# Second attention: the last batch of exponentials stays in SBUF, eight load buffers, and the experts' first weights are loaded a stage later

## The diff under test

The last batch's eight chunks are written to a tile `held` in SBUF and are neither stored nor loaded. The context stage has eight load buffers in place of four. The load of the experts' W1 and b1 is issued at the start of the output stage by SP, not at the start of the context stage by ACT; its tiles are allocated after `held` is given back.

```diff
--- before.py
+++ after.py
@@ -1321,6 +1321,8 @@
         final = lambda b: isinstance(b, int) and b == NB - 1
         first = lambda b: isinstance(b, int) and b == 0
         back = lambda b, g, lag: not first(b) or g >= lag
+        in_held = lambda i: isinstance(i, int) and i >= (NB - 1) * PC
+        ex_of = lambda i, k: c.held[:, i - (NB - 1) * PC, :] if in_held(i) else ex[:, k, :]
 
         @block.sync
         def _(sp):
@@ -1341,6 +1343,7 @@
                                  nrow[64 + r * 8:64 + r * 8 + 8, half, :]).then_inc(rows_in[half], 16)
 
             def store(i, k):
+
                 sp.wait_ge(ex_out, i + 1)
                 sp.dma_start(c.ex_dram[ds(i, 1)].rearrange("a p n -> p (a n)"), ex[:, k, :])\
                     .then_inc(ex_stored[k], 16)
@@ -1366,7 +1369,7 @@
                             sp.wait_ge(b_done, b * PC + 4)
                             sp.sem_inc(stacks_free, 1)
                         load(b + 2, par, 0, rows)
-                    if back(b, g, 2):
+                    if back(b, g, 2) and (g < 2 or not final(b)):
                         store(i - 2, (g - 2) % 4)
                     if g == 1 and not first(b):
                         max_rows(b, par, 1)
@@ -1379,10 +1382,8 @@
                 body(turn * 2 + 2, 0, turn + 1)
             for b in range(NB - 3, NB):
                 body(b, b % 2, b // 2)
-            store(LAST - 1, 2)
-            store(LAST, 3)
             for k in range(4):
-                sp.wait_ge(ex_stored[k], 16 * NB * PC // 4)
+                sp.wait_ge(ex_stored[k], 16 * (NB - 1) * PC // 4)
 
         @block.gpsimd
         def _(pool):
@@ -1516,10 +1517,11 @@
 
             def line(i, k, ke, free):
                 dve.wait_ge(local_out, i + 1)
-                need(dve, summed, i - 3)
-                if free is not None:
-                    dve.wait_ge(ex_stored[ke], free)
-                dve.scalar_tensor_tensor(out=ex[:, ke, :], in0=pT[k][:, :, :].rearrange("p a n -> p (a n)"),
+                if not in_held(i):
+                    need(dve, summed, i - 3)
+                    if free is not None:
+                        dve.wait_ge(ex_stored[ke], free)
+                dve.scalar_tensor_tensor(out=ex_of(i, ke), in0=pT[k][:, :, :].rearrange("p a n -> p (a n)"),
                                          scalar=pla.start, in1=power[:, k, :], op0=ALU.add, op1=ALU.mult)\
                     .then_inc(ex_out, 1)
 
@@ -1605,7 +1607,8 @@
                 if g == 0:
                     need(pe, sums_out, b)
                 for j in range(2):
-                    ins = pe.matmul(pz[32 * j:32 * j + 32, :], onesel[:, g, :], ex[:, g % 4, j * 512:(j + 1) * 512],
+                    ins = pe.matmul(pz[32 * j:32 * j + 32, :], onesel[:, g, :],
+                                    ex_of(i, g % 4)[:, j * 512:(j + 1) * 512],
                                     start=(g == 0), stop=(g == PC - 1), skip_group_check=True)
                 ins.then_inc(summed, 1)
 
@@ -1660,7 +1663,7 @@
 
 
     pla = Pla()
-    RING = 4
+    RING = 8
     with ExitStack() as ctx:
         sb = lambda name, shape, dt: ctx.enter_context(nc.sbuf_tensor(name, shape, dt))
         sem = stage_semaphores(nc, ctx)
@@ -1731,23 +1734,16 @@
             for par in range(2):
                 load_rows(par, par)
 
-            def body(turn, last_turn):
+            with sp.Fori(0, NB // 2 - 1) as turn:
                 for par in range(2):
                     for g in range(PC):
                         i = chunk(turn, par, g)
-                        if last_turn and par == 1 and g >= RING:
-                            continue
                         sp.wait_ge(rounded, i + 1)
-                        sp.dma_start(ex[:, g % RING].rearrange("p a n -> p (a n)"),
+                        sp.dma_start(ex[:, g].rearrange("p a n -> p (a n)"),
                                      c.ex_dram[ds(i + RING, 1)].rearrange("a p n -> p (a n)"))\
-                            .then_inc(loaded[g % RING], 16)
-                    if not last_turn:
-                        sp.wait_ge(spread, chunk(turn, par, PC - 1) + 1)
-                        load_rows(turn * 2 + par + 2, par)
-
-            with sp.Fori(0, NB // 2 - 1) as turn:
-                body(turn, False)
-            body(NB // 2 - 1, True)
+                            .then_inc(loaded[g], 16)
+                    sp.wait_ge(spread, chunk(turn, par, PC - 1) + 1)
+                    load_rows(turn * 2 + par + 2, par)
 
         @block.vector
         def _(dve):
@@ -1782,28 +1778,27 @@
                 for par in range(2):
                     for g in range(PC):
                         i = chunk(turn, par, g)
+                        held = isinstance(turn, int) and turn * 2 + par == NB - 1
                         dve.wait_ge(spread, i + 1)
-                        dve.wait_ge(loaded[g % RING], (turn * 4 + par * 2 + g // RING + 1) * 16)
+                        if not held:
+                            dve.wait_ge(loaded[g], (turn * 2 + par + 1) * 16)
                         if not (first_turn and par == 0 and g < 2):
                             dve.wait_ge(cast, i - 1)
-                        dve.tensor_tensor(pi[:, g % 2], ex[:, g % RING],
+                        now = c.held[:, g, :].rearrange("p (a n) -> p a n", a=2) if held else ex[:, g]
+                        dve.tensor_tensor(pi[:, g % 2], now,
                                           pr[g % 2][:, :].unsqueeze(1).broadcast_to([P, 2, 512]), ALU.mult)\
                             .then_inc(rounded, 1)
                         if g == 3 and not (first_turn and par == 0):
                             context(turn, 1 - par, turn * 2 + par - 1)
 
             body(0, True)
-            with dve.Fori(1, NB // 2) as turn:
+            with dve.Fori(1, NB // 2 - 1) as turn:
                 body(turn, False)
+            body(NB // 2 - 1, False)
             context(None, 1, NB - 1)
 
         @block.scalar
         def _(act):
-
-            for e in range(NE):
-                act.dma_start(c.ew1[:, e], c.ins["L1_ffn_W1"][e].rearrange("(k p) f -> p k f", p=P))\
-                    .then_inc(c.w1_in, 16)
-            act.dma_start(c.eb1[:, :], c.ins["L1_ffn_b1"]).then_inc(c.w1_in, 16)
 
             def body(turn, first_turn):
                 for par in range(2):
@@ -1885,6 +1880,14 @@
         ci_ready, cb_ready, cT_done, cT_out, o_done, o_out, biased, h_done = (
             pair(n) for n in ("ci_ready", "cb_ready", "cT_done", "cT_out", "o_done9", "o_out9", "biased9", "h_done9"))
         block = ctx.enter_context(nc.Block())
+
+        @block.sync
+        def _(sp):
+
+            for e in range(NE):
+                sp.dma_start(c.ew1[:, e], c.ins["L1_ffn_W1"][e].rearrange("(k p) f -> p k f", p=P))\
+                    .then_inc(c.w1_in, 16)
+            sp.dma_start(c.eb1[:, :], c.ins["L1_ffn_b1"]).then_inc(c.w1_in, 16)
 
         @block.gpsimd
         def _(pool):
@@ -2367,13 +2370,15 @@
             c.qs_row, c.qi_row = sb1("qs_row", [P, 2, S], F32), sb1("qi_row", [P, 2, S], F32)
             stage_l1_project(nc, c)
             stage_l1_quantise(nc, c)
-        stage_l1_exponentials(nc, c)
-        expert_weights(nc, c)
         c.inv_dram = dram("inv_dram", (3, NB, PC, 512), BF16)
         with ExitStack() as context:
-            c.ctx = context.enter_context(nc.sbuf_tensor("ctx", [P, NT, D], F32))
-            c.cmax = context.enter_context(nc.sbuf_tensor("cmax", [P, NB], F32))
-            stage_l1_context(nc, c)
+            with ExitStack() as kept:
+                c.held = kept.enter_context(nc.sbuf_tensor("held", [P, PC, 1024], F32, side="right"))
+                stage_l1_exponentials(nc, c)
+                c.ctx = context.enter_context(nc.sbuf_tensor("ctx", [P, NT, D], F32))
+                c.cmax = context.enter_context(nc.sbuf_tensor("cmax", [P, NB], F32))
+                stage_l1_context(nc, c)
+            expert_weights(nc, c)
             stage_l1_output(nc, c)
```

## What the kernel has to compute

```python
exps = m[idx] * xc + c[idx]          # 12 straight pieces in place of exp
sm = exps / (jnp.sum(exps, axis=-1, keepdims=True) + 1e-09)
probs = _quant(sm)                   # one scale from the largest probability of all batches
scores = jnp.einsum('bhqd,bhkd->bhqk', qb, kb) * d ** (-0.5)
ctx = jnp.einsum('bhqk,bhkd->bhqd', probs, _quant(v))
return _qlinear(ctx, Wo, bo)
# behind it, per token, the expert that the router chose:
h = relu(xn @ W1[e] + b1[e]);  y = h @ W2[e] + b2[e]
```

## Where the time went without the edit

| what | before |
| --- | --- |
| median of 3 runs | 2181.22 us (2180.43 to 2183.39) |
| profiled execution | 2180.53 us, span 2178.9 us |
| mean granted TensorE clock | 0.832 |
| busy share of the span | PE 68%, DVE 65%, ACT 48%, POOL 28% |
| moved through DMA | 265.72 MB, mean 122 GB/s |

### Its profile

The page is one execution under the profiler, slowest core; times in us unless marked ns, Lnnn a source line. Parts: engine busy times, 40 slices in busy tenths (PEclk is TensorE's granted clock), DMA queues, the critical chain, the costliest instruction groups (busy, mean ns, idle before and its releaser), DMA issues. The chain is left out here.

```text
span 2178.9 us, 34450 instructions
## 1 busy us (share of the span) xinstructions
PE 1473.2 (68%) x9560; PEld 880.6 (40%) x9561; DVE 1405.8 (65%) x2225; ACT 1036.3 (48%) x1460; POOL 602.2 (28%) x700
## 2 busy tenths in 40 slices
PE   0785888886993600588888888825554451999990
PEld 0673555552331400233333333202222351999990
DVE  6654555653336996699999999848887756222223
ACT  0352444452442733388888887826665210333330
POOL 6101444440000043255455455510002205000005
PEclk9997999997996755699999999955555555999995
DMA  6243332210000014455555555389994222111105
GB/s 225 65 123 109 89 87 85 85 56 0 0 0 0 0 58 147 124 177 184 185 175 184 178 184 178 154 306 316 316 319 173 90 89 80 36 36 36 37 30 159
DMA packets 239873, 265.72 MB, mean 122 GB/s; under 512 B 25138, under 2 KB 199923, under 8 KB 239827
## 3 DMA queue, kind: packets, MB, share of 16 engines
q1 hardware_dynamic: 230514, 238.55, 32.9%
q0 software_dynamic: 6480, 17.70, 2.6%
q10 hardware_dynamic: 2832, 8.95, 1.1%
HBM read 152.65 MB, written 111.80 MB: 121 GB/s over the span
## 5 line engine op out<-in xcount | busy, mean ns | idle before, releaser
L1407 POOL TENSOR_SCALAR stair<-group 128x1024 f16<-128x1024 int16 x256 | 267.5, 1045 | 265.0 <-ACT group L1426 256.9
L1573 PE MATMUL pA<-k_st,q_st 96*128 96x256 bf16 x488 | 96.6, 280 | 144.0 <-DVEq L1484 129.1
L1815 ACT ACTIVATE pb<-pi 128x1024 bf16<-128x1024 int16 x128 | 135.2, 1057 | 110.9 <-DVE pi L1789 107.6
L1789 DVE TENSOR_TENSOR pi<-ex,pr 128x1024 int16<-128x1024 f32 x128 | 154.9, 1219 | 46.9 <-DMA ex<-ex_dram 20.3
L1488 DVE TENSOR_REDUCE nmax<-pA 128x2 f32<-128x512 f32 x244 | 166.2, 681 | 21.9 <-PE pA L1573 21.9
L1592 PE MATMUL pT<-stair,eye 128*128 128x512 f16 x512 | 132.8, 382 | 57.8 <-DVE ex L1522 30.7
L1431 ACT ACTIVATE power<-pT,cols 128x1024 f32<-128x1024 f32 x128 | 142.0, 1109 | 55.9 <-PE pT L1592 54.6
L550 POOL TENSOR_SCALAR_AFFINE_SELECT prob<-prob 128x512 f32<-128x512 f32 x192 | 115.7, 634 | 187.3 <-ACT prob L710 187.3
L1514 DVE SCALAR_TENSOR_TENSOR pT<-fixed,pT 128x1024 f32<-128x1024 int32 x128 | 155.7, 1216 | 9.8 <-PE pT L1599 7.5
L1522 DVE SCALAR_TENSOR_TENSOR ex<-pT,power 128x1024 f32<-128x1024 f32 x128 | 154.9, 1210 | 0.3
L2293 PEld LDWEIGHTS ph<-xT,w_now 128*128 128x128 f32 x1248 | 148.3, 195 | 3.6 <-DVE w_now L2219 0.9
(11 more groups left out here) (324 smaller groups left out, 3066.1 us busy)
## 6 DMA issues: line engine op xcount, KB each, us to landing
ex_dram<-ex SPq DMA_DIRECT2D x128, 512.0 KB, 2.8
ex<-ex_dram SPq DMA_DIRECT2D x128, 512.0 KB, 4.8
qk_dram<-parts SPq DMA_DIRECT2D x32, 768.0 KB, 4.2
q_st<-qk_dram SPq DMA_DIRECT2D x384, 64.0 KB, 2.5
k_st<-qk_dram SPq DMA_DIRECT2D x384, 64.0 KB, 2.4
ew<-in_L_ffn_W ACTq DMA_DIRECT2D x8, 1024.0 KB, 18.7
ew<-in_L_ffn_W SPq DMA_DIRECT2D x8, 1024.0 KB, 8.8
sorted_x<-zero SPq DMA_DIRECT2D x39, 128.0 KB, 3.4
```

Of the source, the lines that this page charges most:

```text
L1407: ins = pool.tensor_scalar(stair[:, k, x, :], group[:, k, :], 250 / 3, off, ALU.mult, ALU.add)
L1573: ins = pe.matmul(slot[:, j * S:(j + 1) * S], q_st[par][0:ONES, h, j * P:(j + 1) * P], k_st[par][0:ONES, h, :], start=True, stop=True, ski ...
L1789: dve.tensor_tensor(pi[:, g % 2], ex[:, g % RING], pr[g % 2][:, :].unsqueeze(1).broadcast_to([P, 2, 512]), ALU.mult)\
L1815: act.activation(pb[:, g % 2], pi[:, g % 2], ACT.Copy).then_inc(cast, 1)
```

## A guess before measuring

VectorE was taken as the nearest limit in the second attention's context part, loads of exponentials second. Gains of 20 + 4 + 4 = 28 us gave 2153 us, range 2143 to 2165.

## Measured

Run time went down by 1.7%.

| what | before | after |
| --- | --- | --- |
| median | 2182.27 us (4 runs, 2180.43 to 2183.39) | 2145.11 us (4 runs, 2142.21 to 2148.69) |
| ratio | | 0.9827, 95% interval 0.981 to 0.9844 |
| profiled execution, span | 2180.53 us, 2178.9 us | 2142.21 us, 2140.6 us |
| mean granted TensorE clock | 0.832 | 0.839 |
| moved through DMA | 265.72 MB | 257.33 MB |

The kernel became 37.2 us faster by the medians, 38.3 us by the two profiled executions. The durations of the stages say where; each is the difference of two times in a timeline of the profiled execution. VectorE's first work in the router begins at 1726.7 us before the change, so the output stage is counted to there and not to about 1717 us.

What follows compares the result with a forecast made beforehand.

Steps and rivals of the forecast that it cites:

- Most of the 20.3 us: Second attention's context loop: eight buffers remove most of VectorE's 20.3 us idle time ending with a load; counted 20 us.
- The time of a batch: Context loop without load waits: (210 - 20) / 16 = 11.9 us a batch, whose 4.19 MB need 353 GB/s.
- The path from memory has room: Context loop: transfers move 312 GB/s, but 410 while experts' first weights load; the 353 GB/s needed fits.
- The chunks kept in SBUF: Context loop: eight kept chunks take 4.2 MB out of the same stretch, counted within the 20 us.
- the stores left out at the end of the exponentials: End of the exponentials: leaving them out gives nothing, as the sums' store ends about as late.
- 4 and 4 us at the head: Head of context stage, weights moved: 4 us from the sums' second half landing, 4 us from the inverses' store.
- The moved weights cost nothing: Weights need 21 us where memory stands still (1680 to 1700 us), long before the experts want them: no cost.
- TensorE stays at the half clock throughout: Whole kernel: TensorE's clock stays at half; no gain or loss counted.
- A deeper queue holds up the rows of inverses: Context loop: rows land behind chunks, TensorE waits 4.8 us in 14 batches, 67 us, time 2220 us; slower chance 0.02.

Runs made afterwards that it cites:

- five chunks on their way: Kernel after the change, each chunk's load waiting until three more chunks are rounded than its buffer needs: 2158.18 us, ratio 0.9891, loop 190.2 us.

## Afterwards

### Why the prediction was right in direction and range, and where it was off

The forecast was 28 us faster, the kernel became 37.2 us faster (2182.27 to 2145.11). The main cause is the number of load buffers in the loop of multiplies: put back from eight to four, with the rest of the change in place, the loop took 211.7 us and not 179.2, 32.5 of the gain. That the time lay in the forecast range, 2143 to 2165 us, is in part luck. The prediction counted 14 us too little for the loop and nothing for the output stage, which cost 5.1 us; without that cost the time would have been about 2140 us, below the range.

**"Most of the 20.3 us" in the loop: right mechanism, sized too small.** This is the step that was off. The prediction took the idle time that the profile put down to the loads (20.3 us) and left out 10.6 us before the same multiply that it put down to TensorE or ScalarE. The loop gained 34.2 us. (The time of a batch was a little off too: the prediction divided 190 of the 210 us from 1460 to 1670 us by 16 batches, but that window holds 124 of the 128 multiplies, 15.5 batches. The rate needed comes out at 342 GB/s in place of 353, which changes nothing in the argument.) One of the waits left out, in the timeline of the kernel before:

```profile
1500.51 1.21 DVE L1789 TENSOR_TENSOR pi<-ex,pr 128x1024 int16<-128x1024 f32 x1
...
1501.89 4.57 SPq L1741 DMA_DIRECT2D ex<-ex_dram  x4
1502.09 1.22 DVE L1789 TENSOR_TENSOR pi<-ex,pr 128x1024 int16<-128x1024 f32 x1 [0.36 <-issue]
...
1503.48 2.48 DVE L1789 TENSOR_TENSOR pi<-ex,pr 128x1024 int16<-128x1024 f32 x2 [0.17 <-DMA ex<-ex_dram]
...
1504.74 1.06 ACT L1815 ACTIVATE pb<-pi 128x1024 bf16<-128x1024 int16 x1 [0.34 <-DVE pi L1789]
...
1506.00 1.06 ACT L1815 ACTIVATE pb<-pi 128x1024 bf16<-128x1024 int16 x1 [0.21 <-DVE pi L1789]
...
1507.16 1.22 DVE L1789 TENSOR_TENSOR pi<-ex,pr 128x1024 int16<-128x1024 f32 x1 [1.20 <-ACT pb L1815]
```

The multiply at 1507.16 waited 1.20 us, by the profile for ScalarE's cast. But by the code it needs the cast of two chunks before, the one from 1504.74, which ended at 1505.80, before VectorE was free at 1505.96. The cast that ended at 1507.06 is of the chunk just before, and isn't needed. What is needed is the fourth chunk after the one at 1500.51: its load went to the same buffer, was issued at 1501.89, and at 4.8 us median and 5.8 at most would land between 1506.7 and 1507.7. So this was a load wait under another name. This is one wait taken apart; for the rest there is the experiment. With four buffers put back 8.1 us beyond the first wait were put down to TensorE and 3.3 to ScalarE; with eight only 1.7, to ScalarE. The group in the kernel before, over the whole loop:

```profile
L1789 DVE TENSOR_TENSOR pi<-ex,pr 128x1024 int16<-128x1024 f32 x128 | 154.9, 1219 | 46.9 <-DMA ex<-ex_dram 20.3 <-PE pr L1831 18.4 <-ACT pb L1815 4.6
```

Without the first wait, of 12.5 us, the idle time before the multiplies was 34.4 us. After the change it was 4.4 us (4.1 before the 120 and 0.3 before the eight kept), 30.0 us less. The busy time fell too, from 154.9 to 151.1 us, though one multiply takes as long as before (1219 and 1217 ns): multiplies that follow without a gap overlap a little in the profile, eight of them taking 9.66 us. The two make 33.8 of the 34.2 us.

**"The path from memory has room": right.** 379 GB/s were reached, with VectorE busy 96 of 100 us, and with the last batch stored and loaded again the loop took 179.1 us. For 512 KB the Trainium skill ("DMA: Bandwidth & Descriptors", Anatomy of one DMA) has a fit for transfers issued through GpSimd, 2.0 us and then 436 GB/s, 3.2 us as an estimate for one alone; these are issued by SP, with several under way, and the trace measured 4.8, 5.2 and 5.8 us with four, five and eight, so no run here shows the lone transfer.

**"The chunks kept in SBUF" counted towards the 20 us: wrong.** 0.1 us in the loop. With eight buffers VectorE sets the pace of the loop, and the bytes left out bought nothing. The prediction gave nothing for the stores left out at the end of the exponentials, and that was right: the sums' load starts at 1423.7 us after the change and started at 1423.2 before.

**"4 and 4 us at the head": sum right, split wrong.** The head, from the load of the sums to the first multiply, gained 7.9 us. The earlier sums gave only 1.1 us, since GpSimd's reduction across partitions was not ready sooner (8.41 us idle before it with no releaser named); the wait around the inverses' store gave 6.3 us, and the rest of the way to the first multiply 0.5. So that the sum came out is luck. With the weights alone moved the head took 23.2 us against 31.8.

That idle time of GpSimd, which begins with a `MODIFY_POOL_CONFIG` on its queue before the largest inverse is ready, differs between the kernels. With the weights' load gone from the head it was shortest with four buffers and longest with eight; first the kernel with the weights alone moved, then the one with eight buffers and the weights one stage later still:

```profile
1435.79 0.38 POOL L1701 PARTITION_ALL_REDUCE smx<-smax  x1 [7.45 <-issue]
...
1443.61 0.38 POOL L1704 PARTITION_ALL_REDUCE smx<-smax  x1 [11.01 <-issue]
```

In the two kernels with four buffers it was 7.5 and 8.0 us, while 196 and 204 GB/s moved, and their heads took 23.2 and 23.5 us. In the four with eight buffers it was 8.4 to 11.0 us, while 333 to 391 GB/s moved, and the heads took 23.9 to 26.1 us. So the first eight loads at once probably cost the head 0.4 us or more, and up to 3.0. That is not shown, since no run changes these first loads alone, and the four kernels with eight buffers differ by 2.6 us among themselves.

**"The moved weights cost nothing": wrong, 5 us.** The experts were never short of them, but GpSimd's first addition in the output stage came after 11.7 us of idle time and not 6.7. With the weights' load moved out of that stage it was 7.1 us, and the stage 58.9 us against 63.5. The trace of the kernel after has the instruction that precedes the addition on GpSimd's queue (duration ns min/median/max, first and last start):

```profile
L1900 POOLq MODIFY_POOL_CONFIG  x14: 1/7/83, 1628.3 to 1657.4; - x14
```

The Trainium skill ("GPSIMD Engine Reference", Instruction dispatch) says that the first call of a freshly loaded GpSimd kernel pays about 6 us for loading code through a DMA, with no instruction of it in the profile; the 6.7 and 7.1 us without other traffic agree. The experiment shows that the weights' traffic lengthens this gap by 4.6 us. That the gap is such a code load, and that the load has to share the path with the weights, is the likely reading, but no run shows it.

**"TensorE stays at the half clock throughout": right where it matters.** In the loop the granted clock was 0.50, the level of 1.2 GHz, before and after. In the output stage after the change it was 0.66 and 0.68 for 10 us, where it had been 0.50; in the second half of these TensorE had no work at all, so it bought little.

**"A deeper queue holds up the rows of inverses", the way to the slower side: did not come.** With eight buffers VectorE's waits for TensorE in the loop were the first one alone, 5.7 us.

**After the router, 1.9 us more were gained, which nothing foresaw.** 1.5 of them lie in the experts' first 32 matrix products: they took 5.22 us and not 6.76, as the granted clock rose from 0.50 earlier in them (0.70 and not 0.54 in the 10 us window that holds their start). In the five other kernels the same stretch took 451.2 to 451.7 us, between 450.3 after and 452.2 before. So it looks like chance of timing, and no run shows more.

### What to carry to other kernels

Where a consumer waits for loads and for other engines at once, the name that the profile puts under its idle time is only that of what ended last. Check one such wait against the code: does the instruction need just that result? Here ScalarE's cast had ended 0.1 us before the multiply began and was not the one it needed. Until that is checked, the load waits lie anywhere between what is put down to the loads (20.3 us here) and the whole idle time (34.4 us), and here 30.0 us went with eight buffers. The time from one use of a buffer to the next, over the consumer's time for one load, gives the least number of buffers, not the right one. With four buffers it was 6.7 us, VectorE needed 1.4 us a chunk, and that asked for five. With five chunks on their way the loop gained two thirds of what eight gave, and the same round trip had grown to 7.4 us. Six and seven were not run. When a large load is moved to a stage whose DMA share is 0, look for small transfers in that stage, and for idle time of GpSimd behind a `MODIFY_POOL_CONFIG`; 8.4 MB cost 5 us in the output stage here.

### What the runs showed of the hardware

- Loads of 512 KB from DRAM: with four, five and eight on their way they moved 312, 356 and 379 GB/s and landed after 4.8, 5.2 and 5.8 us (medians; 5.0 us in the other kernel with four buffers and the last batch kept). The DMA share was 0.91, 0.98 and 0.99: a share of 0.91 was not yet a full path.
- Small transfers beside 8.4 MB of traffic at 410 GB/s: 128 KB stores took 7.0 us to land, 1.8 us without it.
- GpSimd's gap between its reduction across partitions and the first addition: 6.7 and 7.1 us with no other traffic, 11.1 to 12.2 us in five kernels with 8.4 MB on the way. Its gap ahead of the reduction in the head: 7.5 and 8.0 us at about 200 GB/s, 8.4 to 11.0 us at 333 to 391 GB/s.
